# Cross-attention: part of the softmax denominators inverted on ScalarE, and the value matmuls regrouped

**Profiler page.** The page is one execution under the profiler, slowest core; times in us unless marked ns, Lnnn a source line. Parts: engine busy times, 40 slices in busy tenths (PEclk is TensorE's granted clock), DMA queues, the critical chain, the costliest instruction groups (busy, mean ns, idle before and its releaser), DMA issues.

```text
span 241.5 us, 4431 instructions
## 1 busy us (share of the span) xinstructions
PE 220.5 (91%) x1699; PEld 150.5 (62%) x1699; DVE 186.0 (77%) x363; ACT 127.2 (53%) x228; POOL 75.1 (31%) x72
## 2 busy tenths in 40 slices
PE   7899887999999998968899998999999999999980
PEld 2445884876545754746633345888877777777760
DVE  3569659987989999799589983748998888656463
ACT  2424721912245554333225986888867665775422
POOL 5102825691011000010215310346665554333002
PEclk9999799999999999997999999999999999999996
DMA  6970000000000000000000400031440403000003
GB/s 225 386 288 3 0 0 0 5 3 3 0 1 3 0 3 0 3 1 3 0 3 0 130 0 0 3 91 42 130 133 0 130 14 119 0 0 4 0 1 87
DMA packets 4326, 10.95 MB, mean 45 GB/s; under 512 B 329, under 2 KB 2641, under 8 KB 4177
## 3 DMA queue, kind: packets, MB, share of 16 engines
q1 hardware_dynamic: 4160, 10.47, 12.6%
q10 hardware_dynamic: 144, 0.20, 0.2%
HBM read 10.15 MB, written 0.52 MB: 44 GB/s over the span
## 4 chain that ended last, share of the span: by engine, by line
PE 65%; DVE 24%; issue 5%; ACT 2%; DMA 1%; POOLq 0%; POOL 0%; DVEq 0%
PE ps L577 9%; PE ps L579 9%; PE ps L578 9%; PE ps L230 4%; PE ps L344 4%; PE ps L608 4%; DVE oden L1115 4%; PE ps L628 3%; PE ps L459 3%; DVE smax L1139 3%; PE ps L369 2%; DVE pick L1206 2%; PE ps L429 2%; PE ps L440 2%; PE ps L468 2%
## 5 line engine op out<-in xcount | busy, mean ns | idle before, releaser
L732 POOL TENSOR_TENSOR wl<-ew,wh 128x768 fp32r<-128x768 f32 x16 | 30.2, 1888 | 41.5 <-ACT wh L886 41.5
L230 PE MATMUL ps<-zeros 128*128 128x512 bf16 x119 | 34.7, 404 | 2.3 <-DVE zeros L955 1.2
L1259 DVE TENSOR_TENSOR hid<-sg,ps 128x512 f32<-128x512 f32 x32 | 21.7, 685 | 18.4 <-ACT sg L917 12.3
L1262 DVE TENSOR_TENSOR hid_l<-hid,hid_h 128x512 fp32r<-128x512 f32 x32 | 27.2, 876 | 0.9
L577 PE MATMUL ps<-xh,wh 128*128 128x512 f32 x64 | 25.1, 393 | 0.3 <-ACT xl L892 0.3
L579 PE MATMUL ps<-xh,wl 128*128 128x512 f32 x64 | 25.0, 390 | 0.0
L578 PE MATMUL ps<-xl,wh 128*128 128x512 f32 x64 | 24.9, 389 | 0.0
L922 ACT ACTIVATE hid_h<-hid 128x512 fp32r<-128x512 f32 x32 | 20.1, 631 | 5.0 <-DVE hid L1259 5.0
L230 PEld LDWEIGHTS ps<-zeros 128*128 128x128 bf16 x119 | 11.3, 103 | 17.1 <-issue 9.1
L917 ACT ACTIVATE sg<-ps 128x512 f32<-128x512 f32 x32 | 18.9, 594 | 5.7 <-PE ps L579 5.6
L858 ACT ACTIVATE prob<-scen 128x512 f32<-128x512 f32 x16 | 10.1, 629 | 20.3 <-DVE scen L1143 20.3
(11 more groups left out here) (186 smaller groups left out, 483.6 us busy)
## 6 DMA issues: line engine op xcount, KB each, us to landing
ew<-in_ew SPq DMA_DIRECT2D x8, 768.0 KB, 4.3
wb<-in_wb SPq DMA_DIRECT2D x1, 1287.5 KB, 9.2
wa<-in_wa SPq DMA_DIRECT2D x1, 581.5 KB, 5.7
xT<-in_xT SPq DMA_DIRECT2D x2, 256.0 KB, 3.6
ctxT<-in_ctxT SPq DMA_DIRECT2D x1, 512.0 KB, 6.5
x_tm<-in_x SPq DMA_DIRECT2D x1, 512.0 KB, 9.2
out<-x SPq DMA_DIRECT2D x4, 128.0 KB, 1.9
w<-in_w ACTq DMA_DIRECT2D x1, 193.5 KB, 3.7
```

The costliest lines, as they stand in the source:

```text
L230: pe.matmul(ps[:, b, :], zeros[:, 0:P], zeros[:], start=True, stop=True)
L732: pool.tensor_tensor(wl[:, e % 3], ew[:, e % WRING], wh[:, e % 3].bitcast(F32), ALU.subtract).then_inc(s["wl_done"], 1)
L1259: dve.tensor_tensor(hid[:, f, :], sg[:, f, :], ps[:, 2 * f + 1, :], ALU.mult).then_inc(s["hid_done"], 1)
L1262: dve.tensor_tensor(hid_l[:, e % 2, f, :], hid[:, f, :], hid_h[:, e % 2, f, :].bitcast(F32), ALU.subtract).then_inc(s["hl_done"], 1)
```

**Starting point.**

| what | value |
|---|---|
| median of 3 runs | 243.25 us (242.21 to 244.64) |
| the profiled execution | 243.28 us |
| its span | 241.5 us |
| PE busy | 220.5 us, 91% |
| DVE busy | 186.0 us, 77% |
| ACT busy | 127.2 us, 53% |
| chain that ended last, by engine | PE 65%, DVE 24%, issue 5%, ACT 2% |
| chain, reciprocal of the denominators (L1115) | 4% |
| chain, value matmuls (L459) | 3% |

**Task.**

```python
q, k, v = x @ W_Q + b_Q, ctx @ W_K + b_K, ctx @ W_V + b_V     # 16 x 64 x 128 each
sim = einsum('bhqd,bhkd->bhqk', q, k) / sqrt(8)               # 16 heads of width 8
attn = softmax(where(mask, -inf, sim), axis=-1)
out = einsum('bhqk,bhkd->bhqd', attn, v) @ W_O + b_O
x = layernorm(x + out)                                        # then the router, top 32 per expert, experts
```

**Patch.** For units 0 to 5 (`LOGS = 6`) ScalarE computes the inverse denominators as exp(-ln(d)), an Ln from PSUM into the new buffer `lden` and an Exp into `oden`, and VectorE only multiplies. Units 6 and 7 keep VectorE's reciprocal. The value matmuls of a unit are issued together, rotating over the four groups of 32 output partitions, and those with the ones cover 256 columns each: 8 matmuls of 128 columns and 4 of 256 in place of 16 of 128. `probT` has four buffers instead of two. After the loop ScalarE calls Tanh on a small tile. `bring_table(f)` is one ACTIVATE of f on a 128x1 tile.

```diff
+LOGS = 6
-            probT = sa("probT", [P, 2, 4, P])
+            probT = sa("probT", [P, 4, 4, P])
+            lden = sa("lden", [P, 2, 256])
...
-                for rr in range(2):
-                    i = 2 * u + rr
-                    pe.wait_ge(s["pT_done"], i + 1)
-                    for qq in range(2):
-                        for weights in range(2):
-                            for hp in range(2):
-                                j = 2 * rr + hp
-                                c = 2 * (i % 4) + hp
-                                v = const("vones") if weights else vhead[:, 2 * (i // 4) + qq, c].rearrange("p a h x -> p (a h x)")
-                                at = 256 * weights + P * qq
-                                mm = pe.matmul(ps[32 * j:32 * j + 32, 6, at:at + P], v, probT[:, i % 2, 2 * qq + hp, :], start=True, stop=True)
-                    mm.then_inc(s["pv_mm"], 1)
+                pe.wait_ge(s["pT_done"], 2 * u + 2)
+                p = u // 2
+                for qq in range(2):
+                    for j in range(4):
+                        c = 4 * (u % 2) + j
+                        pe.matmul(ps[32 * j:32 * j + 32, 6, P * qq:P * qq + P], vhead[:, 2 * p + qq, c].rearrange("p a h x -> p (a h x)"),
+                                  probT[:, 2 * (u % 2) + j // 2, 2 * qq + j % 2, :], start=True, stop=True)
+                for j in range(4):
+                    mm = pe.matmul(ps[32 * j:32 * j + 32, 6, 256:512], const("vones"),
+                                   probT[:, 2 * (u % 2) + j // 2].rearrange("p (q h) s -> p h q s", h=2)[:, j % 2], start=True, stop=True)
+                mm.then_inc(s["pv_mm"], 1)
...
+            def inverse_denominators(u):
+
+                act.wait_ge(s["pv_mm"], u + 1)
+                if u >= 2:
+                    act.wait_ge(s["oatt_done"], u - 1)
+                act.activation(lden[:, u % 2], ps[:, 6, 256:512], ACT.Ln).then_inc(s["lden_done"], 1)
+                act.wait_ge(s["lden_done"], u + 1)
+                act.activation(oden[:, u % 2], lden[:, u % 2], ACT.Exp, scale=-1.0).then_inc(s["oden_done"], 1)
...
+                if i >= 4 and i % 2 == 0 and i // 2 - 2 < LOGS:
+                    inverse_denominators(i // 2 - 2)
...
-                    if i >= 3:
-                        act.wait_ge(s["pv_mm"], i - 2)
-                    act.activation(probT[:, (i - 1) % 2].rearrange("p c q -> p (c q)"), ps[:, 4 + (i - 1) % 2, :], ACT.Copy).then_inc(s["pT_done"], 1)
+                    if i >= 5:
+                        act.wait_ge(s["pv_mm"], (i - 3) // 2)
+                    act.activation(probT[:, (i - 1) % 4].rearrange("p c q -> p (c q)"), ps[:, 4 + (i - 1) % 2, :], ACT.Copy).then_inc(s["pT_done"], 1)
+
+            bring_table(ACT.Tanh)
...
-                dve.wait_ge(s["pv_mm"], 2 * u + 2)
-                link(dve.reciprocal(oden[:, u % 2], ps[:, 6, 256:512]))
+                if u < LOGS:
+                    dve.wait_ge(s["oden_done"], u + 1)
+                else:
+                    dve.wait_ge(s["pv_mm"], u + 1)
+                    link(dve.reciprocal(oden[:, u % 2], ps[:, 6, 256:512]))
```

More of the change, by code:

```diff
@@ L180, in decoder_kernel @@
             gstd_done ghalf_done gw_done gb_done gcw_done gout_done oT_mm oT_done proj_mm var_done std_done veps_done rstd_done x1_done x1b_done x1T_mm x1T_done
-            mask_zeroed bkm_done kv_mm kspread_done vhead_done q_mm query_done s_mm scen_done smax_done prob_done pT_mm
+            mask_zeroed bkm_done kv_mm kspread_done vhead_done q_mm query_done s_mm lden_done oden_done scen_done smax_done prob_done pT_mm
             pT_done pv_mm oatt_done x2_done x2T_mm x2T_done hr_mm th_done hr_done lg_mm lmax_done lexp_done top_done
```

**Predicted.** VectorE was taken to bound the cross-attention steps at 4.77 us per unit. The sum was 243.25 + 11.7 (table loads) + 2 (lower TensorE clock) - 0.8 (regrouped values) = 256 us, range 248 to 262.

**Outcome.** The kernel now needs 6.2% more time.

| | before | after |
|---|---|---|
| median of 10 runs | 243.44 us (242.21 to 244.76) | 259.15 us (256.84 to 259.67) |
| ratio after / before | | 1.062 (95% interval 1.059 to 1.066) |
| span of the profiled run | 241.5 us | 255.4 us |
| PE / DVE / ACT busy | 220.5 / 186.0 / 127.2 us | 227.1 / 176.0 / 147.2 us |

The change makes the kernel 15.7 us slower. Where some runs of a kernel fell in a slower state (3 of the 13 runs of the kernel before that stand beside the experiments, and 3 of the 10 with `LOGS = 0`), the ratio leaves them out and the median does not.

The account below looks back on a forecast made before the run.

Parts of the forecast that it names:

- The main cause: In the loop, each Ln and the Exp behind it get table loads of their own, two per unit, 1.28 us each.
- The length of a unit: Cross-attention loop: 4.5 us per unit without loads, 7.1 us with two loads (2.6 us), in place of 4.77 us.
- The units 0 to 3 and 5: These units of the loop lose 2.3 us each to the loads, 11.7 us together.
- a wait of VectorE for TensorE in unit 4 alone: In the kernel before, VectorE works without a gap except in unit 4, where it waits 1.48 us for TensorE.
- Unit 4: the step that failed: Unit 4 of the loop stays about level, its first load hiding behind the wait for TensorE.
- a term of 2 us: The idler TensorE may fall to its lower clock, put at +2 us.
- The gain of the regrouped values: Values perhaps 0.4 us shorter where on the path, after unit 3's division and at the end: -0.8 us.
- The rival in the forecast: One table holds both Exp and Ln, so the kernel takes about 240.8 us; faster by over 1% was given 0.20.

Follow-up runs that it names:

- `LOGS = 0`: The changed kernel with all eight reciprocals kept on VectorE, regrouped values, four buffers and extra Tanh call remaining; 242.78 us, ratio 0.994 to the kernel before.

**Why the prediction was right in direction and range, and where its sum was off.**

**The main cause, as forecast.** The forecast was 256 us (248 to 262), because each Ln and the Exp behind it would be given a table load of its own. The measured time is 259.15 us, against 243.44 before. The trace has twelve loads of 1.283 us inside the loop, two in each of the units 0 to 5. They stand between the exponential of a step and the multiply for which VectorE waits, and the next maximum comes behind that multiply in VectorE's program order. So every load is paid in full: with the same Ln and Exp and one table that serves both, the kernel took 240.2 us, with one load put back per unit 249.55 us, and with the two of the change 259.15 us.

The Trainium skill ("ScalarE: Activation LUTs", section on table sets) says that Ln and Exp need one load because one set has both. The kernel with that set loaded by hand agrees, as its loop is free of loads. The changed kernel nevertheless had a load ahead of each Ln and one ahead of each Exp that inverts. Which tables these were, and whether each was needed, no row shows; one more load of the table in place, put in by hand, looks the same in a trace.

**The length of a unit.** The estimate was 7.1 us with loads and 4.5 us without, against 4.77 before. Measured were 7.20 and 4.48 us. Ln and Exp of 256 columns were put at 0.40 us and took 0.38 and 0.42 us. Two loads lengthened a unit by 2.71 us, 0.14 more than their own 2.57, in part because the Ln, which starts 0.09 us before the end of the exponential when no load is between them, starts 1.31 us behind it with one (86.38 to 87.69 us). The Trainium skill ("ScalarE: Activation LUTs", section "What ACT_TABLE_LOAD costs") adds a drain of 1.38 us to each load that switches sets. This case's trace shows none in those 1.31 us, and the measured number decides.

The units 0 to 3 and 5 were to lose 11.7 us together and lost 1.96 + 7.27 + 2.42 = 11.65 us. That the two agree so closely is partly luck. The units 1, 2, 3 and 5 lost 2.42 us each and not 2.33, and unit 0 lost only 1.96. The forecast read a wait of VectorE for TensorE in unit 4 alone, but the trace of before has 0.36 us of it in unit 0 too, and 1.68 us in unit 7. With the regrouped values and four buffers alone, unit 0 was 0.45 us shorter (9.20 us from the loop's first maximum against 9.65), a gain that the forecast had not placed there.

**Unit 4: the step that failed.** The forecast said that this unit stays level, since its first load hides behind the wait for TensorE, and it lost 3.30 us. Of these, 1.71 us are the projection, 3.68 us instead of 1.97 at the lower clock, and 0.3 us the turn behind it. That is the clock's cost, which the forecast had as a term of 2 us, and that size was right. The other 1.3 us are the load that was to be hidden. With one table for both functions this unit took 4.97 us, 1.37 less than the 6.34 of before, and the two loads came on top of that in full: 4.97, 2.71 for the loads and 2.0 for the clock make 9.68 us, and 9.64 were measured. After the turn, ScalarE does the copy, then the exponential of step 12, then the load, in program order. In the kernel before, the copy had a wait for the values, so that the exponential came late, but the reciprocal needed neither. With four buffers the copy no longer waits, but the Ln does stand behind the exponential. The values were done at 110.25 us, before the first load began at 110.42 us. So ScalarE's own chain ended last, and nothing of the load was hidden: from the end of the turn to the multiply pass 4.61 us instead of 3.31.

**The gain of the regrouped values.** The forecast took off 0.8 us, 0.4 in unit 4 and 0.4 at the end, for value matmuls that take less time. They are 0.47 us shorter at full clock (1.07 against 1.54 us). In unit 4, however, they are off the path of the changed kernel. In the last two units TensorE's granted clock was 0.50 up to 128 us and 0.82 in the 4 us behind, and these took 0.24 us more than before. With a clock there of 0.72 to 1.00, as in the kernel before, both the kernel with one table and the one with extra matmuls of zeros took 0.47 us less than before in these units. With all reciprocals left on VectorE, the regrouping and the buffers alone took 242.78 us against 243.4 before, a difference that is not clear of the noise.

The missing gain of the values (0.4 and 0.64 us) and the load of unit 4 (1.3 us) together account for the 2.3 us by which the loop's loss (15.2 us) exceeds the forecast's sum (12.9 us).

**The other side.** The rival in the forecast, one table for both functions, was priced at 240.8 us, and a kernel built that way took 240.2 us. The design could pay; what decided was the loads.

**The clock.** With extra matmuls of zeros that held the full clock from 72 to 120 us, the changed kernel still took 257.96 us and its units 7.19 us, 2.71 more than with one table at the same clock. So the lower clock is no rival for the main cause. Its own cost in the changed kernel is an estimate of 2.7 us: from the loop's first maximum to its last multiply, twelve loads against none cost 60.74 - 41.83 = 18.91 us. Six units at 2.71 us are 16.3 us of it, and the rest is 2.0 us in unit 4, at a clock of 0.50 in its projection, and 0.7 us in the last two units.

**What to carry to other kernels.**

Before a VectorE operation is turned into two functions on ScalarE, ask which table serves each of them, and count the table loads in the compiled loop: at 1.28 us each they outweighed an Ln or Exp of 256 columns (0.4 us) threefold. If one table serves all functions of a loop, load it by name ahead of the loop. Work that moves to an idle engine in the middle of a chain stays in the chain. Here taking a 1.75 us reciprocal off VectorE gained only 0.29 us per unit even without loads, as VectorE then waited 1.4 us for the result.

**What the runs showed of the hardware that was not expected.**

A load of the table that is already in place costs as much as any other. Put between each Ln and its Exp in the kernel with one table, it took 1.283 us, six times, and made the units 1 to 3 1.28 us longer.

Shorter work on TensorE can go with slower work behind it. With the regrouped values and the buffers alone, the granted clock averaged 0.84 in the 4 us up to 96 us and 0.74 in the 4 us behind, and the projection took 3.54 us instead of 1.97. That ate the gain of the values in unit 4: it took 7.47 us from multiply to multiply, against 6.34 before. With one table the clock stayed at 1.00 in the same stretch, where TensorE did the same work in units of 4.48 us instead of 4.77 and was busy 3.18 and 3.17 of 4 us from 84 to 92 us, against 2.89 and 2.94. That the idler TensorE is the cause is argued from one trace of each kernel and was not isolated: with one superfluous load per unit TensorE was busy only 2.13 of the 4 us from 88 to 92 us, and the clock stayed at 1.00 until 100 us.
